# Moving the fourth block's copy, products and scan to an earlier place in the text tiles of an early-fusion kernel

## The chip, the cores and the metric

The kernel runs on one core of a Trainium2 chip. The metric is the device time of one execution in microseconds (us), smaller being better. Engines are named as in the profile: PE is TensorE (its matmuls), PEld its weight loads, DVE is VectorE, ACT is ScalarE, POOL is GpSimd and SP is SyncE, which here only issues DMAs (SPq in the rows).

## The reference

Eight images give token rows (an S4D kernel over 128 heads, 1024 long), eight texts of 512 characters give text rows of 1024 features. Both go through two residual layers with a layer norm in front of each. Cut to what matters:

```python
chars = codebook[idx]                                   # 8 x 512 x 1024, entries +-1
m1 = roll(chars, 1, axis=1); m2 = roll(chars, 2, axis=1)
tri = 0.7 * chars * roll(m1, 1, -1) * roll(m2, 2, -1) + 0.3 * chars
M[t, s] = 0.95 ** (t - s) if t >= s else 0;  M /= M.sum(-1)
text = einsum('ts,bsd->btd', M, tri)                    # a decaying running sum over the text
h = concatenate([token_rows, text], axis=1)             # 8 x (128 + 512) x 1024
h = h + layernorm(h) @ masked(weight).T                 # layer 1
h = h + layernorm(h) @ (dequant(packed) * scales + ortho).T   # layer 2
```

## The kernel before, in words

All engines run hand-written programs side by side and meet through semaphores; each engine does its instructions strictly in the order in which they are written. Ten batches g of four tiles j follow each other, 40 tiles of 128 rows. Tiles of batches 0 to 7 are text tiles, those of 8 and 9 hold token rows. The number i = 4g + j counts them. Columns are encoded half a text at a time, one pair of tiles ahead: the half that belongs to a pair has eight blocks of 128 features, so each tile encodes four, called slots 0 to 3.

A slot of text takes this road. PE makes three matmuls (`gather`: L390 and L392 into one bank, L395 into another) that look up the codebook through a one-hot matrix. ACT copies the first result out with a scale (`gathered`, L576, tile c1s). DVE multiplies it with the second (L816, tile prod), then with the third (L820), and scans it with the decay 0.95 (L828); the three are `encode`. ACT rounds the scanned block to half precision (`high`, L581, tile s_hi) and DVE takes what is left (`low`, L835, tile s_lo). `slot_in` is the first part of it (on PE the gather, on ACT the copy, on DVE `encode`), `slot_out` the last (`high`, `low`). There is one buffer for the copy, one for the product, one pair of banks for the gathers: a gather waits until the slot in front has been multiplied, L390 and L392 for its first product (`prod_ready`), L395 for its second (`enc_ready`).

A tile's rows take this one. ACT and DVE lay the encoded columns out as rows (`rows_high`, L604; `rows_low`, L974). PE multiplies the columns by the first layer's weights, split into high and low halves, in two halves of the output of 24 matmuls each (`layer1`, L403 to L405, bank psA). DVE adds the result to the rows (`residual`, L984); ACT squares (`std`, L611) and normalises (`normalised`: L688 into z, then L692 into the half-precision high part); DVE takes the low part of the normalised rows (`z_low`, L967, tile z_parts). SP turns both by DMA transposes (`turn_z`, L289) and, in odd tiles, the encoded columns of four slots (`turn_h`, L277). One tile later PE multiplies by the second layer's weights (`layer2`, L419 to L421, psB), again in two halves, and DVE adds each half to its rows (`finish`, L962), which frees the bank and, after both, lets SP store the rows.

PE's order in a steady text tile is fixed: gather 0, layer 1 first half, gather 1, layer 1 second half, gather 2, layer 2 first half (of the tile before), gather 3, layer 2 second half. POOL meanwhile raises powers for one of eight groups of token heads at a time; when its result lies ready, PE makes that group's matmuls (`token_group`, L438) after gather 2 of one tile (the tile j = 3 of batches 1 to 5, and tiles (6,1), (6,3) and (7,1)), and POOL then starts the next group. So POOL is at work in the first tiles, and then from the end of each such tile through most of the next.

The order on DVE at the end of a text tile, which the change touches, is in `tile` of the vector program (from L1037): `slot_out(2)`, in odd tiles a one-hot matrix (L807), `finish(i - 1, ..., 0)`, `z_low(i)`, `slot_in(3)`, `slot_out(3)`; the next tile begins with `finish` of the second half and `slot_in(0)`. On ACT it is `tile` of the scalar program (from L659): `slot_out(2)`, `normalised()`, `slot_in(3)`, `slot_out(3)`. The flag `ahead` is there before the change, for slots 0 and 1; it is true in the 28 tiles that encode text from tile (0,2) on.

Of the kernel before, what the change touches and what calls it, by code (L numbers as in the profile page):

```python
# [46 lines left out]
def fusion_kernel(nc, x, x_txt, log_dt, B, inv_A_real, A_imag, codebook, weight, mask,  # L47
# [17 lines left out]
    with ExitStack() as ctx:  # L65
# [151 lines left out]
        def after(eng, s, count):  # L217

            if not isinstance(count, int) or count > 0:
                eng.wait_ge(s, count)  # L220
# [32 lines left out]
        def columns(par, d):  # L253
            return s32[par][:, d if par == 0 else d % 4, :]
# [316 lines left out]
        def _(act):  # L571
            def gathered(n):

                act.wait_ge(c12_done, n + 1)
                after(act, prod_ready, n)
                act.activation(c1s[:, :], psG[:, 0, 0:CW], ACT.Identity, scale=cs[:, 8:9]).then_inc(c1_ready, 1)  # L576

            def high(n, par, d, made, m):

                act.wait_ge(made, m + 1)  # L580
                act.activation(s_hi[par][:, d, :], columns(par, d), ACT.Copy).then_inc(hi_ready, 1)  # L581
# [77 lines left out]
            def tile(g, j):  # L659
# [4 lines left out]
                def slot_in(s):  # L664
                    d = 4 * (j % 2) + s
                    if kind == "text":
                        gathered(KT * (q + 1) + d)
                    elif kind == "token":

                        c = 2 * (q + 1 - 2 * NB)  # L670
                        act.wait_ge(tok_scaled, 1)
                        act.wait_ge(l1_done, 2 * i)
                        act.wait_ge(lo_ready, KT * (q + 1) + d - 3)
                        act.activation(columns(par, d), tok[:, d, c:c + 2, :].rearrange("p a b -> p (a b)"),
                                       ACT.Identity, scale=ks[:, 1:2]).then_inc(tok_copied, 1)

                def slot_out(s):
                    d = 4 * (j % 2) + s
                    if kind == "text":
                        high(KT * (q + 1) + d, par, d, scanned, KT * (q + 1) + d)  # L680
                    elif kind == "token":
                        high(KT * (q + 1) + d, par, d, tok_copied, KT * (q + 1 - 2 * NB) + d)

                def normalised():

                    act.wait_ge(ln_step[1], LNS * i + LN_OUT)
                    after(act, zlo_ready, i)
                    act.activation(z[:, :], hrow[j][:, :], ACT.Identity, bias=ln[1][:, 4:5],  # L688
                                   scale=ln[1][:, 3:4]).then_inc(z_ready, 1)
                    after(act, z_turned, 32 * i)  # L690
                    act.wait_ge(z_ready, i + 1)
                    act.activation(z_rows[0], z[:, :], ACT.Copy, scale=ZS).then_inc(zhi_ready, 1)  # L692
# [4 lines left out]
                ahead = kind == "text" and not tile00 and not tile01  # L697
# [42 lines left out]
                    std(1, i, j)  # L740
                if not tile01:
                    slot_out(2)
                if not tile00:
                    normalised()
                if not tile01:
                    slot_in(3)
                    slot_out(3)
                group = group_of(g, j)
                if group is not None:
                    for b in range(2):  # L750
# [5 lines left out]
                            .then_inc(tok_ready, 1)  # L756

            whole(act, tile)


        @block.vector
        def _(dve):
# [39 lines left out]
            def one_hot(q, par):  # L802
                cols = CW if par == 0 else CW + 2
                loaded = 16 * (q // 2 + 1) if isinstance(q, int) else 16 * batch_of[0]
                dve.wait_ge(ld_idx[par], loaded)
                after(dve, c0_done, KT * (q - 1))
                dve.tensor_scalar(hot[par][:, CW + 2 - cols:CW + 2], idx[par][:, :], pidf[:, 0:1], None,  # L807
                                  ALU.is_equal).then_inc(hot_ready, 1)
# [3 lines left out]
            def encode(q, d, par, i, between=lambda s: None):  # L812

                n = KT * q + d
                dve.wait_ge(c1_ready, n + 1)
                dve.tensor_tensor(prod[:, :], c1s[:, :], psG[:, 0, CW:2 * CW], ALU.mult).then_inc(prod_ready, 1)  # L816
                between(0)
                dve.wait_ge(prod_ready, n + 1)
                dve.wait_ge(c0_done, n + 1)
                dve.scalar_tensor_tensor(out=prod[:, :], in0=prod[:, :], scalar=cs[:, 9:10], in1=psG[:, 1, 0:CW],  # L820
                                         op0=ALU.add, op1=ALU.mult).then_inc(enc_ready, 1)
                between(1)
                dve.wait_ge(enc_ready, n + 1)
                if i is not None and d % 4 == 0:
                    after(dve, l1_done, 2 * i)
                if par == 1:
                    dve.wait_ge(scanned, n - KT + 1)
                dve.tensor_tensor_scan(columns(par, d), decay[:, :], prod[:, :],  # L828
                                       0.0 if par == 0 else s32[0][:, d, CW - 1:CW],
                                       ALU.mult, ALU.add).then_inc(scanned, 1)  # L830
# [87 lines left out]
            def build(r):  # L918

                dve.wait_ge(w2_squared, r + 1)  # L920
                pair = w2_nat(r).rearrange("p (m b) -> p m b", b=2)
                for b, nib in enumerate((w2lo_i, w2hi_i)):
                    ins = dve.scalar_tensor_tensor(out=pair[:, :, b], in0=nib[:, r * HD:(r + 1) * HD],
                                                   scalar=sc28[:, r:r + 1], in1=pair[:, :, b],
                                                   op0=ALU.mult, op1=ALU.add)
                ins.then_inc(w2_built, 1)
# [31 lines left out]
            def finish(i, j, h):  # L958

                dve.wait_ge(l2_done, 2 * i + h + 1)  # L960
                part = hrow[j][:, h * HD:(h + 1) * HD]
                dve.scalar_tensor_tensor(out=part, in0=psB[:, h, :], scalar=ws[1][:, 7:8], in1=part,  # L962
                                         op0=ALU.mult, op1=ALU.add).then_inc(out_ready, 1)
# [73 lines left out]
            def tile(g, j):  # L1037
# [5 lines left out]
                def slot_in(s):  # L1043
                    if kind == "text":
                        encode(q + 1, 4 * (j % 2) + s, par, i)

                def slot_out(s):
                    if kind is not None:
                        low(KT * (q + 1) + 4 * (j % 2) + s, par, 4 * (j % 2) + s)
# [7 lines left out]
                ahead = kind == "text" and not (first and j < 2)  # L1057
# [55 lines left out]
                    slot_out(2)  # L1113
                if j % 2 == 1 and (not isinstance(g, int) or q + 2 < 2 * NB):
                    one_hot(q + 2, j // 2)
                if not first or j >= 1:
                    finish(i - 1, (j + 3) % 4, 0)
                z_low(i)
                if not tile01:
                    slot_in(3)  # L1120
                    if first and j == 0:
                        build(3)
                    slot_out(3)
# [11 lines left out]
                if isinstance(g, int) and (g, j) == (NB - 1, 1):  # L1135
                    dve.wait_ge(kmax_ready, GROUPS)
                    dve.sem_inc(cols_ready, 1)

            whole(dve, tile)
            last = TILES * NBT - 1  # L1140
            finish(last - 1, 2, 1)
# [211 lines left out]
```

## Time and profile before

| what | value |
|---|---|
| time of three runs, median (lowest to highest) | 1035.77 us (1033.17 to 1037.13) |
| the profiled execution's own time | 1034.13 us |
| its span, first to last instruction | 1032.4 us |
| mean granted TensorE clock in it | 0.978 |
| PE busy | 951.9 us (92%) |
| DVE busy | 697.4 us (68%) |
| ACT busy | 458.7 us (44%) |
| POOL busy | 367.9 us (36%) |

The profile shows one execution. A timeline row gives the start, the length, the engine, the line of the kernel, the operation with the tile written and the tiles read, and in brackets how long the engine had stood idle and whose work ended that. Matmuls are drawn longer than the distance at which they follow each other.

### The profile page before, as it was taken

The page shows a single profiled execution, that of the slowest core. Times are in us where ns is not written, and L with a number is a line of the kernel's source. Part 1 is how long each engine was busy: PE and PEld are TensorE (multiplying, and loading weights), DVE is VectorE, ACT ScalarE, POOL GpSimd, SP SyncE. Part 2 cuts the span into 40 slices and gives each one's busy share as a digit, 9 for nine tenths or more (in the row PEclk, how much of TensorE's full clock was granted, in tenths as well). Part 3 has the DMA queues.
Part 4 walks back from the last instruction along what each step waited for, and adds up shares of the span by engine and source line. Part 5 has one row for each costly group of instructions (what it writes and reads, how often), then busy time and mean ns, then how long its engine had stood idle before and what let it go on. Part 6 is the DMA issues. An engine that isn't in the chain of part 4 may idle for free.

```text
span 1032.4 us, 14602 instructions
## 1 busy us (share of the span) xinstructions
PE 951.9 (92%) x4658; PEld 468.3 (45%) x4658; DVE 697.4 (68%) x1549; ACT 458.7 (44%) x780; POOL 367.9 (36%) x492
## 2 busy tenths in 40 slices
PE   3395789999989999998999899999998999999998
PEld 2152444444534544454445445444544444444443
DVE  6979978787777677668766767777877454344432
ACT  3784654444344434443444344444433455354321
POOL 3850099890740092039006600838482000000000
PEclk9997899999999999999999999999999999999999
DMA  9751122433314222222333242323232333422512
GB/s 269 256 149 21 27 61 61 87 65 90 82 41 86 61 66 61 66 61 66 76 92 69 58 85 62 67 62 67 62 62 62 62 74 94 78 62 62 107 56 61
DMA packets 184553, 81.46 MB, mean 79 GB/s; under 512 B 171840, under 2 KB 175040, under 8 KB 184512
## 3 DMA queue, kind: packets, MB, share of 16 engines
q1 hardware_dynamic: 184512, 80.94, 33.5%
q8 instruction: 22, 0.36, 0.2%
q14 instruction: 19, 0.16, 0.1%
HBM read 18.00 MB, written 20.97 MB: 38 GB/s over the span
## 4 chain that ended last, share of the span: by engine, by line
PE 60%; DVE 20%; issue 10%; ACT 8%; DMA 1%; SPq 1%; DVEq 0%; ACTq 0%
PE psA L403 10%; PE psA L404 10%; PE psA L405 10%; PE psB L419 8%; PE psB L421 8%; PE psB L420 8%; DVE s L828 3%; PE psT L438 3%; DVE hrow L974 2%; DVE prod L820 2%; DVE prod L816 2%; ACT z L611 2%; ACT z L688 2%; ACT z_parts L692 1%; DVE w_lo L798 1%
## 5 line engine op out<-in xcount | busy, mean ns | idle before, releaser
L403 PE MATMUL psA<-w_hi,s_hi 128*128 128x512 f16 x640 | 246.4, 385 | 1.9 <-DVE w_lo L798 1.8
L404 PE MATMUL psA<-w_lo,s_hi 128*128 128x512 f16 x640 | 246.3, 385 | 0.0
L405 PE MATMUL psA<-w_hi,s_lo 128*128 128x512 f16 x640 | 245.7, 384 | 0.0
L419 PE MATMUL psB<-w_hi,z_hi 128*128 128x512 f16 x624 | 237.0, 380 | 2.4 <-DVE w_lo L798 2.4
L420 PE MATMUL psB<-w_lo,z_hi 128*128 128x512 f16 x624 | 237.0, 380 | 0.0
L421 PE MATMUL psB<-w_hi,z_lo 128*128 128x512 f16 x624 | 237.0, 380 | 0.0
L611 ACT ACTIVATE z<-hrow,row_mean 128x1024 f32<-128x1024 f32 x80 | 91.9, 1148 | 172.4 <-DVE row_mean L955 105.2
L581 ACT ACTIVATE s_hi<-s 128x256 f16<-128x256 f32 x160 | 66.5, 416 | 224.1 <-DVE s L828 222.6
L1299 POOL TENSOR_TENSOR zg<-zp,ones 128x80 f32<-128x80 f32 x16 | 5.8, 364 | 299.8 <-PE psT L438 299.8
L962 DVE SCALAR_TENSOR_TENSOR hrow<-psB,ws,hrow 128x512 f32<-128x512 f32 x80 | 59.7, 746 | 71.0 <-PE psB L421 70.9
L835 DVE TENSOR_TENSOR s_lo<-s,s_hi 128x256 f16<-128x256 f32 x160 | 85.7, 539 | 29.4 <-ACT s_hi L581 29.4
L405 PEld LDWEIGHTS psA<-w_hi,s_lo 128*128 128x128 f16 x640 | 63.4, 99 | 77.9 <-issue 4.1
L403 PEld LDWEIGHTS psA<-w_hi,s_hi 128*128 128x128 f16 x640 | 63.4, 99 | 73.6 <-issue 4.3
L404 PEld LDWEIGHTS psA<-w_lo,s_hi 128*128 128x128 f16 x640 | 63.4, 99 | 69.5 <-issue 3.3
L421 PEld LDWEIGHTS psB<-w_hi,z_lo 128*128 128x128 f16 x624 | 61.2, 98 | 73.9 <-issue 0.6
L419 PEld LDWEIGHTS psB<-w_hi,z_hi 128*128 128x128 f16 x624 | 61.2, 98 | 70.3 <-DVE w_lo L798 4.8
L420 PEld LDWEIGHTS psB<-w_lo,z_hi 128*128 128x128 f16 x624 | 61.1, 98 | 65.7
L576 ACT ACTIVATE c1s<-psG,cs 128x256 f32<-128x256 f32 x128 | 59.4, 464 | 64.1 <-PE psG L392 63.4
L967 DVE SCALAR_TENSOR_TENSOR z_parts<-z,z_parts 128x1024 f16<-128x1024 f32 x40 | 60.4, 1510 | 31.8 <-ACT z_parts L692 31.8
L816 DVE TENSOR_TENSOR prod<-c1s,psG 128x256 f32<-128x256 f32 x128 | 52.7, 411 | 40.9 <-ACT c1s L576 40.6
L984 DVE SCALAR_TENSOR_TENSOR hrow<-psA,ln,hrow 128x512 f32<-128x512 f32 x80 | 57.8, 749 | 28.3 <-PE psA L405 25.3
L390 PE MATMUL psG<-hot,cb 128*128 128x256 f16 x128 | 36.6, 286 | 42.0 <-DVE prod L816 35.9
(209 smaller groups left out, 1322.2 us busy)
## 6 DMA issues: line engine op xcount, KB each, us to landing
out<-hrow SPq DMA_DIRECT2D x39, 512.0 KB, 3.2
tok<-in_L_attn_weight SPq DMA_DIRECT2D x8, 512.0 KB, 6.5
tok<-in_L_ffn_w_ortho SPq DMA_DIRECT2D x6, 512.0 KB, 4.2
w_hi<-in_L_ffn_base_packed SPq DMA_DIRECT2D x1, 2048.0 KB, 10.3
s<-in_L_attn_mask SPq DMA_DIRECT2D x3, 512.0 KB, 6.8
z_parts<-in_L_attn_mask SPq DMA_DIRECT2D x3, 512.0 KB, 6.4
idx<-in_x_txt SPq DMA_DIRECT2D x8, 129.0 KB, 3.3
idx<-in_x_txt SPq DMA_DIRECT2D x8, 128.0 KB, 3.6
```

The lines of the kernel that those rows point to most:

```text
L403: pe.matmul(psA[:, h, :], hi, wh, start=(k == 0), stop=False)
L404: pe.matmul(psA[:, h, :], hi, wl, start=False, stop=False)
L405: mm = pe.matmul(psA[:, h, :], lo, wh, start=False, stop=(k == KT - 1))
L419: pe.matmul(psB[:, h, :], z_cols[0][:, k, :], wh, start=(k == 0), stop=False)
L420: pe.matmul(psB[:, h, :], z_cols[0][:, k, :], wl, start=False, stop=False)
L421: mm = pe.matmul(psB[:, h, :], z_cols[1][:, k, :], wh, start=False, stop=(k == KT - 1))
L581: act.activation(s_hi[par][:, d, :], columns(par, d), ACT.Copy).then_inc(hi_ready, 1)
L611: act.activation(z[:, :], hrow[j][:, :], ACT.Square, bias=row_mean[l][:, 0:1], accum_out=row_var[l][:, 0:1]).then_inc(var_ready[l], 1)
L816: dve.tensor_tensor(prod[:, :], c1s[:, :], psG[:, 0, CW:2 * CW], ALU.mult).then_inc(prod_ready, 1)
L835: dve.tensor_tensor(s_lo[par][:, d, :], columns(par, d), s_hi[par][:, d, :], ALU.subtract)\
L962: dve.scalar_tensor_tensor(out=part, in0=psB[:, h, :], scalar=ws[1][:, 7:8], in1=part, op0=ALU.mult, op1=ALU.add).then_inc(out_ready, 1)
L967: dve.scalar_tensor_tensor(out=z_rows[1], in0=z[:, :], scalar=ZS, in1=z_rows[0], op0=ALU.mult, op1=ALU.subtract).then_inc(zlo_ready, 1)
```

## The change

In the 28 tiles where `ahead` holds, ACT copies slot 3's gather before it normalises, and DVE makes slot 3's two products and its scan before it finishes the first half of the tile before and takes the low part of the normalised rows. `slot_out(3)` keeps its place on both. PE's, POOL's and SP's programs are the same.

```diff
@@ tile of the scalar program (ACT) @@
                 if not tile01:
                     slot_out(2)
+                if ahead:
+                    slot_in(3)
                 if not tile00:
                     normalised()
                 if not tile01:
-                    slot_in(3)
+                    if not ahead:
+                        slot_in(3)
                     slot_out(3)
@@ tile of the vector program (DVE) @@
                     slot_out(2)
                 if j % 2 == 1 and (not isinstance(g, int) or q + 2 < 2 * NB):
                     one_hot(q + 2, j // 2)
+                if ahead:
+                    slot_in(3)
                 if not first or j >= 1:
                     finish(i - 1, (j + 3) % 4, 0)
                 z_low(i)
                 if not tile01:
-                    slot_in(3)
+                    if not ahead:
+                        slot_in(3)
                     if first and j == 0:
                         build(3)
                     slot_out(3)
```

## Rows read from the trace of the kernel before

**Rows 1.** The page's first part: busy us, share of the span, instructions.
```profile
PE 951.9 (92%) x4658; PEld 468.3 (45%) x4658; DVE 697.4 (68%) x1549; ACT 458.7 (44%) x780; POOL 367.9 (36%) x492
```

**Rows 2.** Waits, 145 to 1010 us, PE and then PEld: us in total, times, longest.
```profile
PE psG L390 <- DVE prod L816: 16.0, 8, 2.7
...
PEld psG L395 <- DVE prod L820: 5.4, 14, 0.4
```

**Rows 3.** Timeline of PE: the first gather of the tiles behind four of the long waits.
```profile
297.26 0.28 PE L390 MATMUL psG<-hot,cb 128*128 128x256 f16 x1 [2.54 <-DVE prod L816]
...
393.67 0.40 PE L390 MATMUL psG<-hot,cb 128*128 128x256 f16 x1 [2.54 <-DVE prod L816]
...
489.68 0.29 PE L390 MATMUL psG<-hot,cb 128*128 128x256 f16 x1 [2.53 <-DVE prod L816]
...
584.35 0.28 PE L390 MATMUL psG<-hot,cb 128*128 128x256 f16 x1 [2.50 <-DVE prod L816]
```

**Rows 4.** Stretches behind two waits: us, PE busy (matmuls), granted clock, DMA share, GB/s.
```profile
297.87:301.28 3.41, 3.41 (x9) 0.50 0.87 169
...
489.40:492.80 3.40, 3.00 (x15) 1.00 0.62 120
```

**Rows 5.** Timeline of PE in tile (2,0): gather 3, the tile's last matmuls.
```profile
289.05 0.27 PE L390 MATMUL psG<-hot,cb 128*128 128x256 f16 x1
...
294.13 0.38 PE L420 MATMUL psB<-w_lo,z_hi 128*128 128x512 f16 x1
294.34 0.38 PE L421 MATMUL psB<-w_hi,z_lo 128*128 128x512 f16 x1
```

**Rows 6.** Timeline of DVE at the end of tile (2,0) and in tile (2,1).
```profile
289.30 1.43 DVE L828 TENSOR_TENSOR_SCAN s<-decay,s,prod 128x256 f32<-128x256 f32 x1
...
291.57 0.42 DVE L835 TENSOR_TENSOR s_lo<-s,s_hi 128x256 f16<-128x256 f32 x1
291.90 0.75 DVE L962 SCALAR_TENSOR_TENSOR hrow<-psB,ws,hrow 128x512 f32<-128x512 f32 x1
294.11 2.77 DVE L967 SCALAR_TENSOR_TENSOR z_parts<-z,z_parts 128x1024 f16<-128x1024 f32 x1 [1.46 <-ACT z_parts L692]
296.80 0.41 DVE L816 TENSOR_TENSOR prod<-c1s,psG 128x256 f32<-128x256 f32 x1
297.24 0.48 DVE L820 SCALAR_TENSOR_TENSOR prod<-prod,cs,psG 128x256 f32<-128x256 f32 x1
...
305.69 0.42 DVE L816 TENSOR_TENSOR prod<-c1s,psG 128x256 f32<-128x256 f32 x1 [2.80 <-ACT c1s L576]
```

**Rows 7.** Timeline of ACT at the end of tile (2,0).
```profile
290.76 0.42 ACT L581 ACTIVATE s_hi<-s 128x256 f16<-128x256 f32 x1 [0.83 <-DVE s L828]
291.69 1.24 ACT L688 ACTIVATE z<-hrow,ln 128x1024 f32<-128x1024 f32 x1 [0.51 <-DVE ln L945]
293.02 1.06 ACT L692 ACTIVATE z_parts<-z 128x1024 f16<-128x1024 f32 x1
293.98 0.46 ACT L576 ACTIVATE c1s<-psG,cs 128x256 f32<-128x256 f32 x1
```

**Rows 8.** Timeline of POOL: the last instruction of its group in tile (2,0).
```profile
295.85 1.92 POOL L1323 COPY Yb<-Y 64x1024 f32<-64x1024 f32 x1
```

**Rows 9.** Timeline in tile (2,1), where POOL is idle: gather 3, normalising, low part.
```profile
315.78 0.27 PE L390 MATMUL psG<-hot,cb 128*128 128x256 f16 x1
...
316.05 1.24 ACT L688 ACTIVATE z<-hrow,ln 128x1024 f32<-128x1024 f32 x1 [0.54 <-DVE ln L945]
...
318.47 1.22 DVE L967 SCALAR_TENSOR_TENSOR z_parts<-z,z_parts 128x1024 f16<-128x1024 f32 x1 [1.20 <-ACT z_parts L692]
```

**Rows 10.** Timeline around tile (1,3), which holds a token group: normalising, gather 3, turning, layer 2.
```profile
263.57 1.24 ACT L688 ACTIVATE z<-hrow,ln 128x1024 f32<-128x1024 f32 x1 [0.69 <-DVE ln L945]
...
267.02 0.27 PE L390 MATMUL psG<-hot,cb 128*128 128x256 f16 x1
...
276.89 1.33 SPq L289 DMA_TRANSPOSE z_lo<-z_parts  x1
...
283.87 0.38 PE L419 MATMUL psB<-w_hi,z_hi 128*128 128x512 f16 x1
```

**Rows 11.** DMA issues: count, median us from issue to landing.
```profile
z_lo<-z_parts SPq DMA_TRANSPOSE x39, 3.2
```

## The prediction

> **What bounds the kernel now.** I read the page's first part, then PE's waits from the first steady tile to the last but one, then timelines around the longest of these. PE's matmuls cover 92% of the span [rows 1], so whatever shortens the kernel must be time in which PE stands. From 145 to 1010 us that is nearly one thing: the first gather of a tile waits for DVE's first product of slot 3, 16.0 us in 8 waits [rows 2]. Six of these are 2.5 to 2.7 us, at the end of the tiles j = 0 of batches 2 to 7 (four of them in [rows 3]); the other two are 0.3 and 0.4 us, at the ends of (0,2) and (6,2). A smaller one stands beside it: the third matmul of a gather waits for the second product, 14 times [rows 2].
>
> Tile (2,0) shows how it comes about. Gather 3 is made at 289.05 and PE's last layer 2 matmuls of the tile follow each other at 0.21 us, so the next gather could start at 294.55; it starts at 297.26 [rows 3, 5]. ACT could take gather 3's copy at once, but normalises first and copies at 293.98 [rows 7]. DVE finishes a half at 291.90, stands 1.46 us until the high part of the normalised rows is there, and then needs 2.77 us for the low part, which takes 1.22 us where POOL is idle [rows 6, 9]. Only then, at 296.80, does it make slot 3's product, for a gather that was there 7 us before. POOL's last instruction of the group ends at 297.77 [rows 8], so this happens once a batch, where POOL's group falls on the tile.
>
> **The long waits.** The change adds no instruction, takes none away and issues no DMA; in each of 28 tiles it moves one copy on ACT and three instructions on DVE. In (2,0) gather 3 is long done, so the copy starts when ACT is through with slot 2's high part, at 291.18 (290.76 + 0.42), and ends near 291.65, before the normalising starts at 291.69, which waits for DVE anyway [rows 7]: nothing is pushed back there. DVE is free at 291.90 and makes the products in 0.41 and 0.48 us [rows 6], so both are there near 292.9 with their issue. The next gather needs them at 294.55, 1.6 us later. The wait goes. It was drawn as 16.0 us over the 8; since a matmul is drawn 0.38 long but followed after 0.21 [rows 5], some 0.16 us more lies in each, together 17.3 us. I take all of it: the same pattern repeats in the six long ones within 0.2 us, and the two short ones need less.
>
> **The third matmul.** The view gives 5.4 us in 14 waits [rows 2], 0.39 each, counted from the weight load in front; the matmul itself can lose no more than that and no less than nothing. Two of the 14 lie in a gather 3 that waits for slot 2, which the change doesn't move. For the other 12 I take 0.25, between the ends, since the load that is counted overlaps the matmul ahead: 3.0 us.
>
> **The clock.** Behind five of the six long waits the granted clock falls to half, 1.2 of 2.4 GHz, for 3.41 us; behind the wait that ends at 489.68 it stays at full [rows 4]. What a fall costs is seen in the distances of the waits: 96.41, 96.01 and 94.67 us [rows 3], the last being the batch without a fall. So a fall costs 1.3 to 1.7 us, 1.55 over the two, and five of them 7.8. In all these stretches PE had just stood for over 2 us. With the waits gone I take the falls as gone, all 7.8; the low end is nothing, if a fall also follows smaller gaps.
>
> **What the moved work pushes back.** On DVE the finishing of the first half and the low part come later. In (2,0): products and scan from 291.90, with a scan of 1.43 as in the row beside POOL, end near 294.4; finishing 0.75, to 295.2; the low part 1.22 to 2.77, to 296.4 or 298.0, where it ended at 296.88. Slot 3's low (0.42), the second half's finishing (0.75), the next slot 0's products (0.41, 0.48) follow [rows 6, 9]: the second product lies between 298.6 and 300.2. PE's second gather of the next tile is due 5.5 us behind the first, at 300.06, and its third matmul 0.2 later. So it is met, narrowly at the far end; I cost it at nothing. It also helps that the stretch that DVE stood for ACT's high part (1.46) is now filled with the scan. A bit later DVE has room: before slot 1's product in (2,1) it stood 2.80 us [rows 6]. The bank that the first half's finishing frees is next written more than 10 us later, and the rows are stored only after the second half.
>
> On ACT, in tiles where POOL is idle, gather 3 comes before ACT is through: in (2,1) at 315.78, so the copy ends near 316.7 and the normalising starts there instead of 316.05 [rows 9]; 0.65 us, and DVE, which stood 1.20 us for the high part, has the products to make in that time. In the eight tiles with a token group it is more. In (1,3) gather 3 comes at 267.02, while the normalising ran at 263.57 [rows 10]; now it starts near 267.8, 4.2 us later, and the low part ends near 271.9. What waits for that is SP's turning and behind it layer 2 of the next tile, at 283.87. But SP turned at 276.89, behind the encoded columns, and the result lands 3.2 us after issue, near 280.1 [rows 10, 11]. So the turning isn't held up by the low part now nor then, and 3.8 us are spare behind it. I cost it at nothing; if that cover were gone, it is the slower rival below. SP's other queue entries wait for slot 3's low, which comes no later than before in (2,1) and some 0.3 us later in (1,3).
>
> **The sum.** 17.3 + 3.0 + 7.8 = 28.1 us. In the first batches, where POOL works without a break and DVE's products come just in time, I leave 1 us for small waits of the third matmul that come back elsewhere. So 27 off the profiled execution's 1034.13: 1007 us. The median of the runs lies 1.6 above that execution, about one fall of the clock; where the falls are gone this should be gone too, so 1007 stands for the median.
>
> **Rivals.**
> (a) *A part of the wait comes back at the second gather.* In the rows the low part takes over twice its time while POOL works [rows 6, 9], and the change moves the scan, and in the end the low part too, to other places beside POOL. If the low part can't start at 295.2 but only when POOL is through at 297.77 [rows 8], it ends at 299.0, and the second product at 301.2 against 300.06 to 300.28: about 1 us lost in each of six tiles, 6 us, so 1013; with the clock falling as often as now, 7.8 more, 1021. For it speaks that DVE is busy through all that stretch; against it that the 2.77 us in the row already hold such a wait. The Trainium skill, page "SBUF — State Buffer", section "SBUF: two separate sides", has a rule that speaks against the change here: VectorE, with two inputs in SBUF, and GpSimd take a shared pair of ports by an exclusive lock, for a whole instruction, and the loser stands. By that rule the low part could lose up to a whole POOL instruction and the sum would be that of this rival; that the row's 2.77 is 1.55 over the free 1.22 agrees with it.
> (b) *The change doesn't do what it says*: DVE is the bound of these tiles, moving work within them gains nothing, and the whole wait reappears one gather on, 1034. Against it: DVE's 1.46 us of standing inside the stretch and 2.80 us behind it [rows 6] are room that the order alone leaves unused.
> (c) *Late normalised rows, slower.* In the eight tiles with a token group the normalising starts 4.2 us later. If layer 2 of the next tile stood directly on the turned rows, PE would wait up to 4.2 us there, 33.6 in all, and 1.55 for each fall behind it, 12.4: 46 lost against 27 gained, 1053. It decides from the point where the low part ends some 7 us after the 271.9 that I expect, since the turning issued at 276.89 could be issued 3.8 us later without loss; that distance speaks against it.
>
> **How the numbers follow.** The forecast has 0.75: its terms are rows, and only the clock's part isn't certain. (a) has 0.16, (b) 0.05, (c) 0.04. A measurement of this kernel can tell about 0.5%, 5 us, from no change. Forecast and (a) are faster by more: 0.91. (b) is the same: 0.05. (c) is slower: 0.04. The forecast's own range goes from 1004 (all 28 us, and the low end of the spread between runs) to 1011 (two falls of the clock stay, or small waits of 4 us); taking in the nearer half of (a), 1004 to 1016.
>
> **What would show it.** Right: the first gather of each tile stands 5.5 us behind gather 3, no wait for the first product over 0.5 us between 145 and 1010 us, the granted clock at full from 145 to 1010; in (2,0) ACT's copy in front of the normalising, the low part behind the scan. Wrong in its cover: a wait of the second gather, or of its third matmul, in the tiles j = 1; a wait of layer 2's first matmul for the turned rows; half clock behind a gap of less than 1 us.

## The result, and the profile after

The changed kernel takes 1008.46 us in the median of 4 runs (1006.29 to 1009.21), the kernel before 1036.45 us in the 4 runs beside it; the ratio is 0.9732, with a 95% interval of 0.9706 to 0.9759. The forecast was 1007, the range 1004 to 1016.

First the share of each engine (the page's first part), then one stretch of the steady tiles (us, then busy us of PE, PEld, DVE, ACT and POOL, each with its instructions, the granted clock, DMA share, GB/s).

```profile
PE 941.6 (94%) x4658; PEld 468.6 (47%) x4658; DVE 699.1 (69%) x1549; ACT 457.1 (45%) x780; POOL 369.8 (37%) x492
```

```profile
145.00:985.00 840.00, 839.80 (x4178) 411.95 (x4177) 575.05 (x1297) 371.63 (x641) 312.02 (x413) 1.00 0.33 72
```

Over 840 us PE is covered for 839.80 and the clock is full throughout. The view of PE's waits has no row at all for this stretch, where [rows 2] had 16.0 us. What is left of the late third matmuls is in PEld's waits, 2 of them for 14:

```profile
PEld psG L395 <- DVE prod L823: 0.8, 2, 0.4
```

(Lines of DVE are 3 higher than before, those of POOL 6.) The timeline of PE at the end of tile (2,0) answers to [rows 5] and to the first of [rows 3]: gather 3, the next tile's first gather, and the second with its third matmul.

```profile
289.75 0.27 PE L390 MATMUL psG<-hot,cb 128*128 128x256 f16 x1
...
295.26 0.27 PE L390 MATMUL psG<-hot,cb 128*128 128x256 f16 x1
...
300.77 0.27 PE L390 MATMUL psG<-hot,cb 128*128 128x256 f16 x1
...
300.99 0.27 PE L395 MATMUL psG<-hot,cb 128*128 128x256 f16 x1
```

They follow at 5.51 us, the distance without a wait; before, gather 3 and the next first gather lay 8.21 apart. ACT, which answers to [rows 7], copies ahead of normalising, and the normalising isn't pushed back:

```profile
291.43 0.42 ACT L581 ACTIVATE s_hi<-s 128x256 f16<-128x256 f32 x1 [0.84 <-DVE s L831]
291.76 0.46 ACT L576 ACTIVATE c1s<-psG,cs 128x256 f32<-128x256 f32 x1
292.36 1.24 ACT L688 ACTIVATE z<-hrow,ln 128x1024 f32<-128x1024 f32 x1
293.69 1.06 ACT L692 ACTIVATE z_parts<-z 128x1024 f16<-128x1024 f32 x1
```

And DVE, which answers to [rows 6], with POOL's last two instructions behind it:

```profile
288.91 0.41 DVE L819 TENSOR_TENSOR prod<-c1s,psG 128x256 f32<-128x256 f32 x1
...
292.57 0.41 DVE L819 TENSOR_TENSOR prod<-c1s,psG 128x256 f32<-128x256 f32 x1
293.02 0.48 DVE L823 SCALAR_TENSOR_TENSOR prod<-prod,cs,psG 128x256 f32<-128x256 f32 x1
293.63 0.96 DVE L831 TENSOR_TENSOR_SCAN s<-decay,s,prod 128x256 f32<-128x256 f32 x1
294.51 0.72 DVE L965 SCALAR_TENSOR_TENSOR hrow<-psB,ws,hrow 128x512 f32<-128x512 f32 x1
295.15 2.67 DVE L970 SCALAR_TENSOR_TENSOR z_parts<-z,z_parts 128x1024 f16<-128x1024 f32 x1
297.74 1.25 DVE L838 TENSOR_TENSOR s_lo<-s,s_hi 128x256 f16<-128x256 f32 x1
298.92 0.74 DVE L965 SCALAR_TENSOR_TENSOR hrow<-psB,ws,hrow 128x512 f32<-128x512 f32 x1
299.58 0.40 DVE L819 TENSOR_TENSOR prod<-c1s,psG 128x256 f32<-128x256 f32 x1
300.02 0.48 DVE L823 SCALAR_TENSOR_TENSOR prod<-prod,cs,psG 128x256 f32<-128x256 f32 x1
```

```profile
294.12 2.62 POOL L1328 TENSOR_TENSOR Yb<-Y,ones 64x1024 f32<-64x1024 f32 x1
296.80 1.92 POOL L1329 COPY Yb<-Y 64x1024 f32<-64x1024 f32 x1
```

DVE no longer stands for ACT's high part: the low part at 295.15 has no bracket, where [rows 6] had 1.46 us. The low part is as long as before, 2.67, and slot 3's low takes 1.25 instead of 0.42, so POOL slows DVE as it did; but these two now lie behind the products, and the second gather's third matmul, at 300.99, finds its product done at 300.50.

How much the steady tiles gave is seen between the first gather of tile (0,2) and the last matmul ahead of the final wait, in the timelines of PE. Of the kernel before:

```profile
133.00 0.29 PE L390 MATMUL psG<-hot,cb 128*128 128x256 f16 x1 [2.84 <-DVE hot L807]
...
1016.38 0.38 PE L421 MATMUL psB<-w_hi,z_lo 128*128 128x512 f16 x1
```

And after:

```profile
135.76 0.29 PE L390 MATMUL psG<-hot,cb 128*128 128x256 f16 x1 [2.84 <-DVE hot L810]
...
990.65 0.38 PE L421 MATMUL psB<-w_hi,z_lo 128*128 128x512 f16 x1
```

883.38 us became 854.89: 28.5 us. The opening, which the change doesn't touch, took 2.76 us longer in this execution, so the spans differ by 25.8 only.

### The profile page after: what moved, and what is told of

It reads as the page before. It is cut to its first block, busy times and chain, and to the rows that moved or that the text cites. A ratio compares the mean times of both kernels' runs of the same rounds, so it can differ in the third digit from the quotient of the medians.

```text
span 1006.6 us, 14602 instructions
## 1 busy us (share of the span) xinstructions
PE 941.6 (94%) x4658; PEld 468.6 (47%) x4658; DVE 699.1 (69%) x1549; ACT 457.1 (45%) x780; POOL 369.8 (37%) x492
## 4 chain that ended last, share of the span: by engine, by line
PE 83%; DVE 9%; ACT 3%; issue 2%; SPq 1%; DMA 1%; DVEq 0%; ACTq 0%
PE psA L405 13%; PE psA L404 13%; PE psA L403 13%; PE psB L419 13%; PE psB L421 13%; PE psB L420 13%; PE psT L438 3%; DVE s L831 1%; PE psG L395 1%; PE psG L390 1%; PE psG L392 1%; DVE w_lo L801 1%; DVE tok L909 1%; DVE hrow L977 1%; ACT z L611 1%
## 5 line engine op out<-in xcount | busy, mean ns | idle before, releaser
L403 PE MATMUL psA<-w_hi,s_hi 128*128 128x512 f16 x640 | 243.5, 380 | 2.6 <-DVE w_lo L801 2.5
L404 PE MATMUL psA<-w_lo,s_hi 128*128 128x512 f16 x640 | 243.5, 380 | 0.0
L977 DVE SCALAR_TENSOR_TENSOR hrow<-h_rows_lo,rowscale,hrow 128x1024 f32<-128x1024 f16 x40 | 61.1, 1527 | 18.6 <-ACT hrow L604 18.6
L970 DVE SCALAR_TENSOR_TENSOR z_parts<-z,z_parts 128x1024 f16<-128x1024 f32 x40 | 62.5, 1562 | 5.2 <-ACT z_parts L692 5.2
```

Source lines behind the costliest of these rows:

```text
L403: pe.matmul(psA[:, h, :], hi, wh, start=(k == 0), stop=False)
L404: pe.matmul(psA[:, h, :], hi, wl, start=False, stop=False)
L970: dve.scalar_tensor_tensor(out=z_rows[1], in0=z[:, :], scalar=ZS, in1=z_rows[0], op0=ALU.mult, op1=ALU.subtract).then_inc(zlo_ready, 1)
L977: dve.scalar_tensor_tensor(out=rows, in0=h_rows[1][:, :, j % 2, :], scalar=rowscale[:, col:col + 1], in1=rows, op0=ALU.mult, op1=ALU.add, ...
```

## The experiments

The theory: the low part of the normalised rows, slowed by POOL and behind a wait for ACT, held slot 3's products and so the next tile's first gather, and letting them pass removes the waits and the falls of the clock that follow. Its rivals: one engine's order alone does it; the gain is spread over all tiles; the order makes the waits, with POOL or without; the late normalised rows cost something that is hidden.

### One engine's order alone

DVE's order changed, ACT's as before (the changed kernel with this taken back):

```diff
@@ tile of the scalar program @@
-                if ahead:
-                    slot_in(3)
                 if not tile00:
                     normalised()
                 if not tile01:
-                    if not ahead:
-                        slot_in(3)
+                    slot_in(3)
```

> Only DVE's order is changed; ACT still normalises before it copies slot 3's gather. Theory (the wait falls only as far as both engines' orders let it): in tile (2,0) the copy ended at 294.44 in the kernel before, so the first product is made near 294.9 and the second near 295.4 against a gather due at 294.55. About 0.4 us is then left at the first gather, 0.3 us at its third matmul and, since finishing and the low part now stand behind the products, up to 0.8 us at the next gather: 1 to 1.5 us in each of six tiles, 6 to 9 us over the changed kernel, so 1014 to 1018 us; the clock falls at most once or twice, since no wait is over 1 us. In the other tiles nothing, since the copy is there before the products are due. Rival (DVE's order does it all, ACT's copy has time enough where it was): 1008 us, as the changed kernel.

Measured: 1017.1 us, ratio to the kernel before 0.9807 (0.9779 to 0.9835). PE's waits from 145 to 985 us (us in total, times, longest), a row of the stretch 145 to 990 us, and DVE in tile (2,0):

```profile
PE psG L390 <- DVE prod L816: 3.7, 9, 1.1
```

```profile
145.00:990.00 845.00, 839.66 (x4158) 407.76 (x4157) 562.94 (x1292) 372.49 (x638) 308.06 (x415) 1.00 0.33 72
```

```profile
300.88 0.42 DVE L816 TENSOR_TENSOR prod<-c1s,psG 128x256 f32<-128x256 f32 x1 [2.48 <-ACT c1s L576]
```

The time is the expected one, by another distribution. At the six tiles little is left of the first gather's wait (0.17 us in the view behind (2,0)) and the next gather doesn't wait at all; the longest waits, 0.77 and 1.07 us, are in the first batches, where I had expected none. Late third matmuls make up much of the rest: PEld's waits have 18 of them (5.8 us in the view), where the changed kernel has 2. DVE stands 2.48 us for ACT's copy: both engines have to be reordered, and ACT's part is worth about 9 us. The clock doesn't fall in this stretch.

ACT's order changed, DVE's as before:

```diff
@@ tile of the vector program @@
-                if ahead:
-                    slot_in(3)
                 if not first or j >= 1:
                     finish(i - 1, (j + 3) % 4, 0)
                 z_low(i)
                 if not tile01:
-                    if not ahead:
-                        slot_in(3)
+                    slot_in(3)
```

> Only ACT's order is changed; DVE still finishes the half and takes the low part before slot 3's products. Theory: DVE's products stay behind the low part, at 296.80 in tile (2,0), so the six long waits and the falls of the clock stay: no gain, 1035 to 1040 us. The upper end is for the eight tiles with a token group, where the normalising now waits for gather 3 and the low part, and with it the products, come some 2.3 us later: the second product near 272.4 against a gather due at 272.5, so a few tenths of us there at most. Rival (the copy was what came late): 1008 to 1015 us.

Measured: 1028.7 us, ratio 0.9925 (0.9901 to 0.995): neither of the two. PE's waits from 145 to 985 us, a row of the stretch 145 to 1005 us, PE's gathers around the end of tile (2,0), and DVE at the end of tile (1,3):

```profile
PE psG L390 <- DVE prod L819: 14.0, 15, 1.2
```

```profile
145.00:1005.00 860.00, 843.92 (x4169) 408.22 (x4168) 558.54 (x1294) 369.77 (x639) 309.31 (x414) 1.00 0.32 70
```

```profile
293.53 0.28 PE L390 MATMUL psG<-hot,cb 128*128 128x256 f16 x1 [0.83 <-DVE prod L819]
300.61 0.29 PE L390 MATMUL psG<-hot,cb 128*128 128x256 f16 x1 [1.10 <-DVE prod L819]
```

```profile
270.69 0.75 DVE L965 SCALAR_TENSOR_TENSOR hrow<-psB,ws,hrow 128x512 f32<-128x512 f32 x1 [3.08 <-PE psB L421]
273.69 1.23 DVE L970 SCALAR_TENSOR_TENSOR z_parts<-z,z_parts 128x1024 f16<-128x1024 f32 x1 [2.25 <-ACT z_parts L692]
```

In the tile with a token group the normalised rows are late by what the prediction said, and here DVE stands 2.25 us for them, with nothing to fill it. It comes late into tile (2,0), and the one wait of 2.5 us is split in two, 0.83 at gather 3 and 1.10 at the next first gather. PE stands about as long in all: 14.0 against 16.0 us at the first matmuls of its gathers, but 20 late third matmuls (7.5 us in PEld's waits) against 14 (5.4 us). Yet the clock is full from 145 to 1005 us, and the median is 8.0 us under the kernel before. In PE's timelines, from the first gather of tile (0,2) to the last matmul ahead of the final wait, the run takes 876.81 us (136.64 to 1013.45) for 883.38, 6.6 us less. Counted in the distances of the matmuls, it loses 0.8 us less at the first matmuls and 1.8 us more at the third ones, so that some 7.6 us are the price of the five falls, put by the prediction at 7.8.

### Which tiles

The change where j = 0 alone, and everywhere but there (`if ahead` becomes `if ahead and j == 0`, or `j != 0`, on both engines):

```diff
-                if ahead:
+                if ahead and j == 0:
                     slot_in(3)
...
-                    if not ahead:
+                    if not (ahead and j == 0):
                         slot_in(3)
```

> The change is made in the tiles j = 0 alone, where POOL's group falls on the tile's end. Theory (six tiles carry nearly all): the six waits of 2.5 to 2.7 us and the five falls of the clock go; the two waits of 0.3 and 0.4 us and some five late third matmuls of 0.25 us stay: 1 to 3 us over the changed kernel, 1010 to 1012 us. Rival (the other 21 tiles give a good part, by DVE being further ahead when POOL's group begins): 1018 us or more, with waits of over 1 us left in the tiles behind j = 0.

> The change is made in every tile but those with j = 0. Theory: the six long waits and the falls of the clock stay; only the two short waits and some late third matmuls go: 1 to 3 us under the kernel before, 1033 to 1036 us. Rival (the other tiles give a good part): 1026 us or less, with the six waits shorter by over 1 us each.

Measured: j = 0 alone 1011.12 us, ratio 0.9749 (0.972 to 0.9777); all but j = 0 1031.47 us, ratio 0.9937 (0.9907 to 0.9967). PE's waits, of the first from 145 to 985 us:

```profile
PE psG L390 <- DVE prod L819: 0.7, 2, 0.4
```

and of the second from 145 to 1010 us:

```profile
PE psG L390 <- DVE prod L819: 15.2, 6, 2.7
```

Six waits carry the gain, as the theory has it, and the other tiles some 3 us. The second run came 1.5 us under what was expected. Its six waits are unchanged, but in its profiled execution four of them have a fall behind them, where five had one before, and the mean clocks of its executions, 0.980 to 0.983 against 0.978 to 0.980 for the kernel before on that chip, fit fewer falls in the others too. It isn't the place in the kernel that decides: the wait behind tile (4,0) has a fall here and had none before, and with those behind (5,0) and (7,0) it is the other way round. What does decide it, no run here settles.

### POOL's part

POOL's work on seven of the eight groups left out, in the kernel before and in the changed one (PE still makes its matmuls on what group 0 left):

```diff
@@ the pool program @@
             group(0)
             with pool.Fori(1, GROUPS) as g:
-                group(g)
+                pool.wait_ge(kmm_done, 2 * g)
+                pool.tensor_tensor(zg[:, 0, :, :], zp[:, 0, :, bass.ds(HG * g, HG)],
+                                   ones[:, 0:LOGS * HG].rearrange("p (a b) -> p a b", a=LOGS), ALU.mult).then_inc(uy_ready, 1)
```

> The kernel before, with POOL's work on seven of its eight token groups left out (each is one small product now; the powers of group 0 stand for all, so the token rows are not the reference's). Theory (POOL at work beside DVE makes the low part late, and that makes the six waits): without it the low part takes 1.2 us, the products of slot 3 are there 0.9 us ahead of the next gather as in the quiet tiles j = 2, the six waits and the falls of the clock go, and only the small waits of the first batches stay: 1009 to 1012 us. Rival (the order of the work alone makes them, POOL adds little): waits of over 1 us stay at the tiles j = 0, 1022 us or more.

> The changed kernel with the same seven groups of POOL's work left out. Theory (PE already waits for nothing between 145 and 985 us): as the changed kernel, 1006 to 1009 us, and 1 to 3 us under the kernel before without these groups. Rival (POOL still costs the changed kernel something through DVE): 1004 us or less.

Measured: 1009.62 us (ratio to the kernel before 0.9746, 0.9701 to 0.979) and 1009.4 us (0.9741, 0.9696 to 0.9787). PE's waits in the first from 145 to 985 us, and DVE in its tile (2,0):

```profile
PE psG L390 <- DVE prod L816: 0.3, 1, 0.3
```

```profile
295.11 1.23 DVE L967 SCALAR_TENSOR_TENSOR z_parts<-z,z_parts 128x1024 f16<-128x1024 f32 x1 [1.47 <-ACT z_parts L692]
296.25 0.41 DVE L816 TENSOR_TENSOR prod<-c1s,psG 128x256 f32<-128x256 f32 x1
```

With POOL silent the old order has no long wait either: the low part takes 1.23 us for 2.77, though DVE still stands 1.47 us for ACT. So it takes both, the old order and POOL's work, to make the waits, and the change removes them by the order. That run alone doesn't tell which of DVE's slowed instructions matters; the next runs do. Between the two kernels 1 to 3 us were expected; 0.2 us were measured, inside the spread of the runs.

### What has to pass the low part

The scan left behind the low part, only the products ahead:

```diff
@@ tile of the vector program @@
+                def finish_and_low(s):
+                    if s == 1:
+                        if not first or j >= 1:
+                            finish(i - 1, (j + 3) % 4, 0)
+                        z_low(i)
+
                 if ahead:
-                    slot_in(3)
-                if not first or j >= 1:
-                    finish(i - 1, (j + 3) % 4, 0)
-                z_low(i)
+                    encode(q + 1, 4 * (j % 2) + 3, par, i, finish_and_low)
+                else:
+                    finish_and_low(1)
```

> As the changed kernel, but only the two products of slot 3 stand ahead; its scan follows the low part. Theory (a gather waits for products alone): the first gathers don't wait, and the next tile's second product comes near 301.0 where the third matmul of the second gather is due at 301.0: 1008 to 1010 us. Rival (the scan has to be early as well, since ACT's rounding and slot 3's low wait for it and the tile ends later): 0.5 to 1 us at the second gathers behind the six tiles, 1012 to 1016 us.

Measured: 1016.14 us, ratio 0.9809 (0.9763 to 0.9856). The time is the rival's, 0.1 us over the end of its range, but the wait lies at another place: PE's waits from 145 to 985 us, and the gather that waits, which is gather 3 of tile (2,0), ahead of the place where the scan was expected to be missed.

```profile
PE psG L390 <- DVE prod L819: 4.6, 7, 0.8
```

```profile
291.98 0.28 PE L390 MATMUL psG<-hot,cb 128*128 128x256 f16 x1 [0.67 <-DVE prod L819]
```

It goes back to the tile with the token group, (1,3): with the scan last, slot 3's low, the search for the groups' maximum and the next slot all come late. DVE starts slot 0's product of tile (2,0) 4.07 us behind that tile's first gather (278.68 against 274.61), where in the changed kernel it is 1.79 us (275.02 against 273.23), and in tile (2,0), where POOL slows DVE, this isn't made up. In the changed kernel the product of slot 2 ends at 289.32 for a gather at 289.75; 0.4 us is all there is, as in the kernel before (288.66 for 289.05).

The other way round, only the low part passed, the finished half still ahead:

```diff
@@ tile of the vector program @@
-                if ahead:
-                    slot_in(3)
                 if not first or j >= 1:
                     finish(i - 1, (j + 3) % 4, 0)
+                if ahead:
+                    slot_in(3)
                 z_low(i)
```

> As the changed kernel, but DVE finishes the first half ahead of slot 3's products and scan; only the low part is passed. Theory (it is the low part and its wait for ACT that must be passed; the finished half takes 0.7 us and is ready by then): the second product in tile (2,0) near 294.2 where the third matmul is due at 295.5, and the scan still fills the wait for the normalised rows: 1007 to 1010 us, as the changed kernel. Rival (each thing passed counts): 0.7 us at each of six tiles, 1012 us or more.

Measured: 1008.3 us, ratio 0.9746 (0.9723 to 0.9769), and no row among PE's waits from 145 to 985 us. The finished half didn't need to be passed: passing the low part is enough.

### How late the normalised rows may be

The first normalising instruction made four times more, and then twice more, in the eight tiles with a token group:

```diff
@@ normalised, of the scalar program @@
                     after(act, zlo_ready, i)
+                    late = group_of(g, j)
+                    for n in range(4 if late is not None else 0):
+                        act.activation(z[:, :], hrow[j][:, :], ACT.Identity, bias=ln[1][:, 4:5],
+                                       scale=ln[1][:, 3:4]).then_inc(z_late, 1)
+                        act.wait_ge(z_late, 4 * late + n + 1)
```

> The changed kernel with the first normalising instruction of 1.2 us made four times more in the eight tiles with a token group, so that the normalised rows come some 5.3 us later there. By the prediction's third rival nothing is lost before they are 7 us late, since only their turning waits for them: 1008 us. By the rival to it, DVE's own queue decides: slot 3's low, the finished second half and slot 0's products all stand behind the low part, slot 0's second product would come near 281.3 in tile (2,0) against a gather due at 278.7 to 279.0, so PE waits some 2 us at the second gather of the next tile and some 1 us more later on: 1020 to 1034 us.

> As the run with the first normalising instruction made four times more in the tiles with a token group, but twice more: the normalised rows come some 2.7 us later there. Theory after that run (DVE's queue behind the low part decides, and in tile (2,0) of the changed kernel slot 2's product is there only 0.4 us before gather 3): slot 0's second product near 278.6 just meets the second gather, slot 1's product comes near 281.5 instead of 279.7, and gather 3 waits 1 to 1.5 us in seven tiles: 1013 to 1020 us. Rival (2.7 us are spare): 1007 to 1010 us.

Measured: four times 1036.7 us, ratio 1.0019 (0.9991 to 1.0046); twice 1016.38 us, ratio 0.9814 (0.9797 to 0.983). PE's waits with four, from 145 to 985 us, and DVE at the end of tile (1,3) (lines of PE are 1 higher than in the changed kernel, those of DVE 6):

```profile
PE psA L404 <- DVE s_lo L844: 9.7, 7, 1.5
PE psG L391 <- DVE prod L825: 8.5, 7, 1.2
PE psB L420 <- DMA z_lo<-z_parts: 2.3, 2, 1.7
```

```profile
275.73 1.39 DVE L976 SCALAR_TENSOR_TENSOR z_parts<-z,z_parts 128x1024 f16<-128x1024 f32 x1 [5.07 <-ACT z_parts L698]
277.04 2.11 DVE L844 TENSOR_TENSOR s_lo<-s,s_hi 128x256 f16<-128x256 f32 x1
```

and with two:

```profile
PE psG L391 <- DVE prod L825: 5.2, 7, 0.8
```

Five us of lateness in eight tiles cost 28 us, the whole gain, and half of it 8 us. Only the last, small row is the turned rows that the prediction had watched. The others are DVE's queue: behind the low part stands slot 3's low, for which layer 1 of the next tile waits at its last weights, and behind that slot 0's products. With two, the seven waits are at gather 3, as expected, but shorter: at most 0.8 us where 1 to 1.5 were expected. The cost with four is 2.7 us above the expected range, since I had not counted layer 1, and since the clock fell twice: behind the waits in tile (5,0), where the second gather waits 2 us after layer 1 did, and behind those in tile (6,2). Here are the two waits of tile (5,0) and the stretch behind them (us, PE busy with its matmuls, granted clock, DMA share, GB/s):

```profile
564.03 0.38 PE L404 MATMUL psA<-w_hi,s_hi 128*128 128x512 f16 x1 [1.35 <-DVE s_lo L844]
...
566.05 0.40 PE L391 MATMUL psG<-hot,cb 128*128 128x256 f16 x1 [1.22 <-DVE prod L825]
```

```profile
565.79:569.20 3.41, 3.15 (x9) 0.50 0.78 151
```

The five other pairs of such waits had no fall behind them.

## Why the prediction was right, and where it wasn't

**The long waits.** As said: all of them are gone, the copy lies in the gap ahead of the normalising and the products stand ready 1.8 us before the gather (293.50 against 295.26). That POOL's work is needed for the waits is shown by the kernel before without POOL's groups; that it is the low part that has to be passed, by the run that passes nothing else (1008.3 us); that the six tiles j = 0 carry it, by the two runs that split the tiles. In the distances of PE's matmuls the eight waits come to 17.3 us, as the prediction had it.

**The third matmul.** 2 late ones are left of 14, those of a gather 3, as named. No run removes them alone, but PE's timelines give their size: a third matmul starts 0.11 us behind the second of its gather when nothing is late, and in (2,1) of the kernel before 0.40 us (297.78 against 297.38). Over the 14 the excess is 3.4 us, and over the 2 that are left 0.5: 2.9 us, for 3.0.

**The clock.** No fall is left between 145 and 985 us, and the run with ACT's order alone, where PE stands about as long but in shorter waits, gives some 7.6 us for five falls estimated at 7.8 (the prediction's own distances give 1.54 us each, 7.7). The changed kernel has no wait left here that a fall could follow. Shorter waits would not have been a safe ground: with the first normalising instruction made four times more, pairs of waits of 1.2 to 1.5 us had two falls behind them.

**The sum.** 28.1 us before the deduction, 28.5 measured between the two fixed points. The 1 us kept back for small waits wasn't needed. Against the medians, 1036.45 to 1008.46, it is 28.0; the forecast of 1007 was 1.5 us low. It had taken the 1.6 us by which the median lay above the profiled execution for a fall of the clock that goes too, and the runs don't bear that out: the executions of the kernel before spread without it (1034.08 us at a mean clock of 0.978, 1039.77 at 0.980).

**What was pushed back.** The second product of the next slot 0 was put at 298.6 to 300.2 where PE's second gather was due at 300.06; the whole tile lies 0.7 us later in the second trace, so 299.3 to 300.9, and it came at 300.50, against 300.77 and 300.99. The parts were off: the low of slot 3 took 1.25 for 0.42, the scan 0.96 for 1.43. The Trainium skill, page "SBUF — State Buffer", section "SBUF: two separate sides", would have each of these, whose two inputs lie in SBUF, stand until a POOL instruction that reads SBUF and was first is through. The trace agrees: the low part, 1.22 us alone, ends 1.1 us after POOL's next to last instruction does; slot 3's low, 0.42 us alone, ends 0.3 us after the last one; and the finished half, which reads PSUM, keeps its 0.7 us beside POOL.

**The step that failed** stands in the tiles with a token group. The prediction costed the normalised rows' 4.2 us at nothing, because only SP's turning waits for them, and put the point where the slower rival decides at some 7 us (its own rows, the turning issued at 276.89 with 3.8 us spare against a low part that ends at 271.9, would give 8.8). The first half came true, in ACT's and DVE's timelines of tile (1,3):

```profile
268.14 0.47 ACT L576 ACTIVATE c1s<-psG,cs 128x256 f32<-128x256 f32 x1 [4.56 <-PE psG L392]
268.51 1.23 ACT L688 ACTIVATE z<-hrow,ln 128x1024 f32<-128x1024 f32 x1
```

```profile
268.65 0.42 DVE L819 TENSOR_TENSOR prod<-c1s,psG 128x256 f32<-128x256 f32 x1 [3.79 <-ACT c1s L576]
...
270.92 1.57 DVE L970 SCALAR_TENSOR_TENSOR z_parts<-z,z_parts 128x1024 f16<-128x1024 f32 x1
272.42 0.68 DVE L838 TENSOR_TENSOR s_lo<-s,s_hi 128x256 f16<-128x256 f32 x1
```

and nothing was lost, but for another reason than the one given. It is slot 3's products and scan, and not the turning, that cover the lateness: DVE makes them while ACT normalises, and the low part follows without a bracket. Where they don't (ACT's order alone), DVE stands 2.25 us. And the spare time is not 7 us: 2.7 us more already cost 8, since DVE's queue behind the low part feeds PE by two more roads, slot 3's low and the next products, and in the next tile one of these products is there only 0.4 us ahead of its gather. The rival did not come true for this change, but its price and its point were read from the wrong consumer.

## What to carry to other kernels

When two in-order engines feed each other, look for the place where one stands for the other while a third engine's next input lies ready in its queue: moving that input into the gap cost nothing here. It needed both engines' orders: DVE's alone gave 72% of the gain, ACT's alone 28%, and that through the clock. Before a delayed result is costed at nothing, list everything behind it in the waiting engine's queue and each one's consumer, not only the consumer of the result. And a stall of TensorE can cost more than its length: here waits of 16 us in all took another 7.6 us with them, lost at half clock.

## What the runs showed of the hardware

Of six waits of TensorE of 2.5 to 2.7 us (16.0 us with two short ones), five had a fall to 1.2 GHz behind them. With ACT's order alone, 15 waits of at most 1.2 us (seven pairs, 7 us apart, and one more; 14.0 us in all) had none. With the first normalising instruction made four times more, seven pairs of waits of 1.3 to 1.5 and 1.2 us, 2 us apart, had two. So a fall here needed no single wait of 2.5 us, and a long wait didn't always bring one.

Beside a busy POOL, VectorE's subtraction for a slot's low part, with both inputs in SBUF, took from 0.41 us to 2.11 us for the same shape, and its products, with one input in PSUM, stayed at 0.4 to 0.5 us.
